# Two half stores in place of one: the first ahead of the DMA transpose, the second behind it

## The chip, the core and the metric

The kernel runs on one core of a Trainium2 chip. The core has five engines that run side by side: TensorE (PE in the profile) multiplies matrices, VectorE (DVE), ScalarE (ACT) and GpSimd (POOL) work on elements, and SyncE (SP) here does nothing but issue transfers. 16 DMA engines move the data between HBM and the on-chip memory SBUF. The engines meet through semaphores. The metric is the device time of one execution in microseconds (us). The kernel before took 1738.57 us (median of three runs, 1736.51 to 1738.71).

## The reference

The input x has 32 images of 512 channels and 56 x 56 pixels in float32. Per image:

```python
xn = gn(x)                                              # 32 groups of 16 channels, mean and variance
f  = relu(einsum('nchw,oc->nohw', xn, W_conv) + b_conv) # 1x1 convolution, 512 -> 128 channels
g  = relu(xn.mean((2, 3)) @ W_conv.T + b_conv)
kern1 = ((g[:, :, None] * wk  + bk ) * wck  + bck ).reshape(N, 128, 5, 5)
kern2 = ((g[:, :, None] * wk2 + bk2) * wck2 + bck2).reshape(N, 128, 3, 3)
o1, o2 = dw_conv(f, kern1, dil=1, pad=2), dw_conv(f, kern2, dil=2, pad=2)
y1, y2 = [einsum('nchw,oc->nohw', o, W_fuse) + b_fuse for o in (o1, o2)]   # 128 -> 256 channels each
out = x + concatenate([y1, y2], axis=1)
```

The depthwise kernels depend on the image, since they are made from its pooled features.

## The kernel before

**Tiling.** An image is cut into seven groups of eight rows (GROUPS, GROUP_ROWS); a group is a chunk of 448 pixels, and the 512 channels are four tiles of 128 partitions. A chunk of x is thus 128 x 4 x 448 float32, 917,504 B. x_ring holds 14 chunks (RING): a chunk is loaded into it, read by several engines, the result is added in place, and it is stored from there. All 224 chunks (CHUNKS) go through the ring, one in each step; a step is named by its group g = 7n + j, image n, row group j.

**One step.** Each engine has its own loop over images with seven steps written out. In step g:
- TensorE does the two depthwise convolutions of group g as matmuls over the transposed features ft (`bands`, lines 905 to 907, into even_bank and odd_bank), then the first 1x1 convolution of group g + 2 (`conv_in`, lines 843 to 845, into f_bank), then the fusing convolution of group g in two channel halves h = 0 and 1 (`fuse`, into y_banks). Each product is made of three matmuls, of a rounded part and its remainder.
- ACT rounds x and the bands, makes f of group g + 2 out of f_bank (L530, L535) and rounds it into fp (L542). fp is a single buffer, so L542 waits until the transpose of the group before has read it (semaphore t_done).
- POOL makes the remainders: of x (L386), and of f (L393), which completes fp and raises fl_ready.
- SP then issues the DMA transpose of fp into ft (`transpose`, L294), called the turn in what follows: 128 x 1792 float16, 458,752 B from SBUF to SBUF. TensorE waits for it (t_done) before the bands of group g + 2.
- DVE makes the remainders of the bands (L763), the statistics of a chunk ten groups ahead (L657, it waits for that chunk's load), and adds y to x_ring (`add_y`, L773), half h = 0 first and then half h = 1, which raises y_added. Half h covers channel tiles h and h + 2. In the steps j = 3 and j = 4 it also does the small work of the next image's normalization.

**SP's order.** SP works its list in order, and all its transfers go out on one queue. In step g it issues: the turn of group g + 2, the store of chunk g - 1 (it waits for both adds of group g, as the last rows of chunk g - 1 are finished by them), the load of chunk g + 12 into the place from which chunk g - 2 was stored (it waits for that store, y_stored). So the order of the transfers is fixed by the order of SP's program, `step` at line 317, and each one waits for all ahead of it to be issued.

**The two ends.** At the start 13 chunks are loaded at once. At the end the last chunk goes out in three pieces (L346 twice, L349 for the last rows), behind the last whole store.

## Time and profile before

| | before |
|---|---|
| median of three runs | 1738.57 us |
| the profiled execution | 1736.14 us |
| its span on the core | 1734.4 us |
| TensorE busy | 1700.6 us, 98% |
| POOL, DVE, ACT busy | 82%, 79%, 73% |
| moved by DMA | 514.49 MB, 297 GB/s over the span |
| share of TensorE in the chain that ended last | 92% |
| granted TensorE clock | 0.999 |

The chain that ended last is followed back from the last instruction, step by step, to what released it. Its shares add up to the span, so the 92% mean that for most of the time the end of the kernel hung on TensorE's own work. The busy share of an engine is something else: an average over the whole span, the start and the end included.

### The profile page before, as it was taken

How to read it: one execution, taken by the hardware profiler on the slowest of the kernel's cores; microseconds unless marked ns; L12 is line 12 of the kernel's file. 1: busy time of each engine (PE TensorE's matmuls, PEld its weight loads, DVE VectorE, ACT ScalarE, POOL GpSimd, SP SyncE). 2: the span in 40 equal slices, each digit the busy share in tenths (PEclk: the TensorE clock that was granted, in tenths of full speed). 3: DMA queues.
4: the chain of work that ended last, by engine and by line, in shares of the span. 5: the costliest groups of instructions: out<-in, count | busy, mean ns of one | idle time of the engine just before them, and what ended most of it. 6: DMA issues, size and time to landing. Idle time of an engine off the chain costs nothing.

```text
span 1734.4 us, 56745 instructions
## 1 busy us (share of the span) xinstructions
PE 1700.6 (98%) x19679; PEld 1572.1 (91%) x19679; DVE 1368.0 (79%) x2376; ACT 1268.2 (73%) x2188; POOL 1422.7 (82%) x1342
## 2 busy tenths in 40 slices
PE   5999999999999999999999999999999999999997
PEld 4889999999999999999999999999999999999997
DVE  7778888778878788888788888788887787887864
ACT  3667777777777777777777777777777777777774
POOL 7778888888888888888888888888888888888883
PEclk9999999999999999999999999999999999999999
DMA  8799999999999999999999999999999999999976
GB/s 296 181 287 304 305 301 307 314 304 304 304 302 308 315 301 307 302 307 314 302 306 302 305 301 315 305 305 302 304 305 314 305 302 306 302 308 314 299 203 201
DMA packets 646547, 514.49 MB, mean 297 GB/s; under 512 B 416768, under 2 KB 646400, under 8 KB 646528
## 3 DMA queue, kind: packets, MB, share of 16 engines
q1 hardware_dynamic: 645664, 513.86, 100.5%
q10 hardware_dynamic: 864, 0.40, 0.1%
q8 instruction: 10, 0.16, 0.0%
q14 instruction: 9, 0.07, 0.0%
HBM read 205.92 MB, written 205.52 MB: 237 GB/s over the span
## 4 chain that ended last, share of the span: by engine, by line
PE 92%; DMA 3%; POOL 1%; ACT 1%; SPq 1%; DVE 1%; issue 0%; DVEq 0%; POOLq 0%; ACTq 0%
PE f_bank L843 11%; PE f_bank L845 10%; PE f_bank L844 10%; PE y_banks L843 10%; PE y_banks L844 10%; PE y_banks L845 10%; PE even_bank L905 7%; PE even_bank L907 7%; PE even_bank L906 7%; PE odd_bank L906 3%; PE odd_bank L907 3%; PE odd_bank L905 3%; DMA ft<-fp 2%; DMA x_ring<-in_x_dram 2%; POOL fp L393 1%; PE y_banks L952 1%
## 5 line engine op out<-in xcount | busy, mean ns | idle before, releaser
L386 POOL TENSOR_TENSOR x_lo<-x_ring,x_hi 128x448 fp32r<-128x448 f32 x896 | 930.0, 1070 | 4.5 <-ACT x_hi L521 4.4
L657 DVE BATCH_NORM_STATS2 stats<-x_ring 128x6 f32 (+1 forms) x896 | 510.3, 615 | 224.7 <-DMA x_ring<-in_x_dram 223.9
L393 POOL TENSOR_TENSOR fp<-f_pair,fp 128x896 f16<-128x896 f32 x223 | 423.5, 1899 | 253.3 <-ACT fp L542 253.3
L773 DVE SCALAR_TENSOR_TENSOR x_ring<-y_banks,bfuse,x_ring 128x896 f32 (+3 forms) x512 | 513.1, 1018 | 41.2 <-PE y_banks L845 40.8
L521 ACT ACTIVATE x_hi<-x_ring 128x448 fp32r (+1 forms) x896 | 465.8, 566 | 0.0
L905 PE MATMUL even_bank<-band_hi,ft 128*128 128x96 f16 (+3 forms) x3136 | 385.9, 202 | 2.9 <-DMA ft<-fp 1.7
L907 PE MATMUL even_bank<-band_hi,ft 128*128 128x96 f16 (+3 forms) x3136 | 386.5, 201 | 0.0
L906 PE MATMUL even_bank<-band_lo,ft 128*128 128x96 f16 (+3 forms) x3136 | 386.2, 202 | 0.0
L843 PE MATMUL f_bank<-x_hi,wn_hi 128*128 128x448 f32 (+1 forms) x896 | 348.2, 389 | 2.6 <-ACT f_pair L530 1.4
L905 PEld LDWEIGHTS even_bank<-band_hi,ft 128*128 128x128 f16 x3136 | 296.7, 98 | 50.5 <-issue 46.1
L845 PE MATMUL f_bank<-x_hi,wn_lo 128*128 128x448 f32 (+1 forms) x896 | 328.6, 367 | 0.0
L844 PE MATMUL f_bank<-x_lo,wn_hi 128*128 128x448 f32 (+1 forms) x896 | 328.3, 366 | 0.0
L843 PE MATMUL y_banks<-o_hi,wfuse_hi 128*128 128x448 f32 x896 | 327.3, 365 | 0.4 <-DVE o_lo L763 0.3
L844 PE MATMUL y_banks<-o_lo,wfuse_hi 128*128 128x448 f32 x896 | 326.4, 364 | 0.0
L845 PE MATMUL y_banks<-o_hi,wfuse_lo 128*128 128x448 f32 x896 | 325.8, 364 | 0.0
L907 PEld LDWEIGHTS even_bank<-band_hi,ft 128*128 128x128 f16 x3136 | 300.2, 98 | 0.6
L906 PEld LDWEIGHTS even_bank<-band_lo,ft 128*128 128x128 f16 x3136 | 300.1, 98 | 0.0
L542 ACT ACTIVATE fp<-f_pair 128x896 f16<-128x896 f32 x224 | 212.5, 949 | 104.3 <-DMA ft<-fp 102.2
L530 ACT ACTIVATE f_pair<-f_bank,bias_f,f_scale 128x448 f32<-128x448 f32 x224 | 162.4, 725 | 153.1 <-PE f_bank L845 151.8
L907 PE MATMUL odd_bank<-band_hi,ft 128*128 128x96 f16 (+1 forms) x1568 | 211.8, 204 | 0.0
L906 PE MATMUL odd_bank<-band_lo,ft 128*128 128x96 f16 (+1 forms) x1568 | 210.1, 204 | 0.0
L905 PE MATMUL odd_bank<-band_hi,ft 128*128 128x96 f16 (+1 forms) x1568 | 208.4, 204 | 0.0
(122 smaller groups left out, 2548.0 us busy)
## 6 DMA issues: line engine op xcount, KB each, us to landing
x_ring<-in_x_dram SPq DMA_DIRECT2D x224, 896.0 KB, 6.3
out_dram<-x_ring SPq DMA_DIRECT2D x223, 896.0 KB, 4.9
ft<-fp SPq DMA_TRANSPOSE x224, 4.1
out_dram<-x_ring SPq DMA_DIRECT2D x2, 336.0 KB, 4.6
wconv_raw<-in_L_conv_W_conv_dram ACTq DMA_DIRECT2D x1, 256.0 KB
out_dram<-x_ring SPq DMA_DIRECT2D x1, 224.0 KB, 4.5
wfuse_raw<-in_L_conv_W_fuse_dram ACTq DMA_DIRECT2D x1, 128.0 KB
taps_row<-in_L_conv_wck_dram ACTq DMA_DIRECT2D x2, 0.0 KB
```

Source lines behind the costliest of these rows:

```text
L386: pool.tensor_tensor(x_lo[:, s, t, 0:CHUNK], x_ring[:, t, bass.ds(at, CHUNK)], x_hi[:, s, t, 0:CHUNK].bitcast(F32), ALU.subtract).then_inc ...
L393: pool.tensor_tensor(fp[:, 1, :], f_all, fp[:, 0, :], ALU.subtract).then_inc(fl_ready, 1)
L521: nc.scalar.activation(x_hi[:, small_slot(j), t, 0:CHUNK], x_ring[:, t, bass.ds(at, CHUNK)], ACT.Copy).then_inc(xh_ready, 1)
L542: nc.scalar.activation(fp[:, 0, :], f_all, ACT.Copy).then_inc(fh_ready, 1)
L657: ins = nc.vector.bn_stats(stats[:, t, bass.ds(BN * k, BN)], x_ring[:, t, bass.ds(at, CHUNK)])
L773: ins = nc.vector.scalar_tensor_tensor(xs, y_halves[:, h, :, lo:hi], bfuse[:, h:h + 1], xs, ALU.add, ALU.add)
L843: nc.tensor.matmul(dst, w[0], m[0], start=start, stop=False)
L844: nc.tensor.matmul(dst, w[0], m[1], start=False, stop=False)
L845: return nc.tensor.matmul(dst, w[1], m[0], start=False, stop=stop)
L905: nc.tensor.matmul(dst, fh, bh, start=fresh and q == 0, stop=False, skip_group_check=True)
L906: nc.tensor.matmul(dst, fh, bl, start=False, stop=False, skip_group_check=True)
L907: ins = nc.tensor.matmul(dst, fl, bh, start=False, stop=q == order[-1], skip_group_check=True)
```

## The change

Each whole store of a chunk becomes two transfers of 128 x 2 x 448 float32, 458,752 B each: half h takes the channel tiles h and h + 2, which is what one add finishes. In step g SP now issues the first half of chunk g - 1 ahead of the turn, as soon as the first add of group g is done; then the turn; then the second half, when the second add is done; then the load. The halves have semaphores of their own (half_stored and y_stored), and a load waits for both halves of the chunk whose place it takes. The last chunk's three pieces stay as they are. The other engines run the same instructions in the same order.

```diff
+        half_stored = [sem(f"half_stored{k}") for k in range(GROUPS)]
...
-            def store(n, j):
+            def store(n, j, h):
 
                 k = group_no(n, j)
-                sp.wait_ge(y_added, Y_START + y_no(k + 1, 1))
+                sp.wait_ge(y_added, Y_START + y_no(k + 1, h))
                 sp.sem_inc(sp_paced, 1)
-                sp.dma_start(out_chunks[k // GROUPS, :, :, bass.ds(k % GROUPS * CHUNK, CHUNK)],
-                             x_ring[:, :, bass.ds((k % RING) * CHUNK, CHUNK)]).then_inc(y_stored[j], 16)
+                sp.dma_start(out_chunks[k // GROUPS, :, h:h + 3:2, bass.ds(k % GROUPS * CHUNK, CHUNK)],
+                             x_ring[:, h:h + 3:2, bass.ds((k % RING) * CHUNK, CHUNK)])\
+                    .then_inc(y_stored[j] if h else half_stored[j], 16)
...
                     sp.wait_ge(y_stored[j - 1], stores_of(n if j > 0 else n - 1))
                     sp.sem_inc(sp_paced, 1)
+                    sp.wait_ge(half_stored[j - 1], stores_of(n if j > 0 else n - 1))
+                    sp.sem_inc(sp_paced, 1)
...
             def step(n, j, plain):
                 g = group_no(n, j)
+                before = (n, j - 1) if j > 0 else (n - 1, GROUPS - 1)
+                if plain or g > 0:
+                    store(*before, 0)
                 if plain or g + CONV_LEAD < CHUNKS:
                     transpose(g + CONV_LEAD, j + CONV_LEAD)
...
                 if plain or g > 0:
-                    before = (n, j - 1) if j > 0 else (n - 1, GROUPS - 1)
-                    store(*before)
+                    store(*before, 1)
                     if plain or 0 < g - 1 < CHUNKS - AHEAD:
                         load_ahead(*before)
```

On SP, in the middle of the loop over images (step j = 2), the kernel before has these rows from one load to the next. The names are destination and source, the numbers the shape of the SBUF side, and in brackets stand the semaphores that are waited for:

```order
L312 DMA x_ring<-in_x_dram 128x4x448
L289 REGISTER_ALU
L294 DMA_TRANSPOSE ft<-fp 128x14x128 [waits fl_ready,windows_read]
L300 ISA
L302 ISA [waits y_added]
L302 ISA
L302 DMA out_dram<-x_ring 128x4x448
L310 ISA
L312 ISA [waits y_stored0]
L312 ISA
L312 DMA x_ring<-in_x_dram 128x4x448
```

The changed kernel has these in the same place, behind the load of the step before:

```order
L303 ISA [waits y_added]
L303 ISA
L303 DMA out_dram<-x_ring 128x2x448
L290 REGISTER_ALU
L295 DMA_TRANSPOSE ft<-fp 128x14x128 [waits fl_ready,windows_read]
L301 REGISTER_ALU
L303 ISA [waits y_added]
L303 DMA out_dram<-x_ring 128x2x448
L312 ISA
L316 ISA [waits y_stored0,half_stored0]
L316 ISA
L316 DMA x_ring<-in_x_dram 128x4x448
```

A transfer of half the size, with a wait for y_added of its own, has come to stand between the load of the step before and the turn; the other half stands where the whole store stood, and the load waits for two semaphores.

At the end of SP's program, the last turn and all that follows, in the kernel before:

```order
L294 DMA_TRANSPOSE ft<-fp 128x14x128 [waits fl_ready,windows_read]
L302 DMA out_dram<-x_ring 128x4x448 [waits y_added] x3
L346 DMA out_dram<-x_ring 128x2x336 [waits y_added] x2
L349 DMA out_dram<-x_ring 128x4x112 [waits y_added]
```

and in the changed kernel:

```order
L295 DMA_TRANSPOSE ft<-fp 128x14x128 [waits fl_ready,windows_read]
L303 DMA out_dram<-x_ring 128x2x448 [waits y_added] x5
L352 DMA out_dram<-x_ring 128x2x336 [waits y_added] x2
L355 DMA out_dram<-x_ring 128x4x112 [waits y_added]
```

Three whole stores have become five halves behind the turn and one ahead of it, and the three pieces of the last chunk follow as before.

## Rows read from the trace of the kernel before

**Rows 1.** Busy time of each engine over the span, from the page.
```profile
PE 1700.6 (98%) x19679; PEld 1572.1 (91%) x19679; DVE 1368.0 (79%) x2376; ACT 1268.2 (73%) x2188; POOL 1422.7 (82%) x1342
```
**Rows 2.** Waits of TensorE, 30 to 140 us: total us, times, longest.
```profile
PE even_bank L905 <- DMA ft<-fp: 1.7, 3, 1.1
PE f_bank L843 <- ACT f_pair L530: 1.4, 1, 1.4
PE f_bank L843 <- POOL wn_lo L412: 1.1, 1, 1.1
PE small_bank L866 <- ACT dev L503: 0.3, 1, 0.3
```
**Rows 3.** Waits over the whole span, of DVE, ACT and SP's queue.
```profile
DVE stats L657 <- DMA x_ring<-in_x_dram: 223.9, 158, 2.6
...
ACT fp L542 <- DMA ft<-fp: 102.2, 174, 2.8
...
SPq L290 <- POOL fp L393: 831.1, 223, 5.8
```
**Rows 4.** Stretches: loop; hole; store, its slow end; load; turn; store alone.
```profile
core 0: us, PE busy (x) PEld busy (x) DVE busy (x) ACT busy (x) POOL busy (x), PEclk, DMA share, GB/s
200.00:400.00 200.00, 200.00 (x2321) 185.37 (x2318) 159.79 (x279) 149.79 (x257) 167.53 (x154) 1.00 1.04 308
824.00:825.25 1.25, 1.25 (x8) 1.16 (x7) 1.15 (x3) 1.01 (x3) 1.25 (x2) 1.00 0.08 30
804.25:805.25 1.00, 1.00 (x7) 0.73 (x6) 1.00 (x2) 0.54 (x2) 0.40 (x1) 1.00 1.02 395
806.00:807.00 1.00, 1.00 (x30) 1.00 (x27) 1.00 (x2) 0.74 (x2) 1.00 (x1) 1.00 0.96 208
807.25:809.25 2.00, 2.00 (x25) 1.91 (x22) 1.26 (x2) 1.78 (x4) 2.00 (x3) 1.00 1.04 387
802.25:803.75 1.50, 1.50 (x9) 1.37 (x8) 0.85 (x2) 0.76 (x2) 1.50 (x3) 1.00 1.15 224
1690.00:1692.00 2.00, 2.00 (x42) 1.78 (x41) 1.80 (x2) 1.40 (x3) 0.51 (x2) 1.00 1.05 401
```
**Rows 5.** Timeline of SP's issues, 800 to 832 us: start, duration, what.
```profile
800.77 1.54 SPq L294 DMA_TRANSPOSE ft<-fp  x1
802.86 0.57 SPq L302 DMA_DIRECT2D out_dram<-x_ring  x1
803.91 0.39 SPq L312 DMA_DIRECT2D x_ring<-in_x_dram  x1
808.02 1.52 SPq L294 DMA_TRANSPOSE ft<-fp  x1
...
815.27 1.54 SPq L294 DMA_TRANSPOSE ft<-fp  x1
...
824.05 1.52 SPq L294 DMA_TRANSPOSE ft<-fp  x1
```
**Rows 6.** Timelines of DVE, ACT, POOL and TensorE, 804 to 814 us.
```profile
804.50 1.13 DVE L773 SCALAR_TENSOR_TENSOR x_ring<-y_banks,bfuse,x_ring 128x896 f32 x1
...
813.71 2.14 DVE L773 SCALAR_TENSOR_TENSOR x_ring<-y_banks,bfuse,x_ring 128x896 f32 x2
...
804.85 0.95 ACT L542 ACTIVATE fp<-f_pair 128x896 f16<-128x896 f32 x1 [0.46 <-DMA ft<-fp]
...
805.97 1.89 POOL L393 TENSOR_TENSOR fp<-f_pair,fp 128x896 f16<-128x896 f32 x1 [1.32 <-ACT fp L542]
...
806.10 0.20 PE L905 MATMUL even_bank<-band_hi,ft 128*128 128x80 f16 x1
```
**Rows 7.** The turn's line, all 224: time from issue to landing.
```profile
DMA to landing us min/median/max: 4.0/4.1/5.6
```
**Rows 8.** The end, 1714 to 1735 us: DVE's last whole adds, SP's last transfer.
```profile
1724.83 2.35 DVE L773 SCALAR_TENSOR_TENSOR x_ring<-y_banks,bfuse,x_ring 128x896 f32<-128x896 f32 x2 [0.75 <-PE y_banks L845]
...
1729.36 1.29 SPq L349 DMA_DIRECT2D out_dram<-x_ring  x1
```

More of the change, by code:

```diff
@@ L351, in _ @@
             for j in range(GROUPS):
+                sp.wait_ge(half_stored[j], stores_of(N - 1 if j < GROUPS - 1 else N - 2))
                 sp.wait_ge(y_stored[j], stores_of(N - 1 if j < GROUPS - 1 else N - 2))
```

## The prediction

> **What bounds the kernel now.** I read the busy shares first: TensorE is busy 98% of the span, the next engine 82% [rows 1]. A share that high can still hide waits, so the waits of TensorE came second: four short ones between 30 and 140 us, 4.5 us together (1.7 + 1.4 + 1.1 + 0.3) [rows 2]; the same view asked for 140 to 1714 us answers with no row at all. A stretch inside the loop agrees: 200.00 us busy out of 200.00 [rows 4]. So from the second image on TensorE is the bound, and its work is the same before and after the change. All the change can do there is to make TensorE wait.
>
> Third, what comes close behind it. DVE waits 223.9 us for loads, ACT 102.2 us for the turn (the DMA transpose of fp into ft) [rows 3]. Both are off the path, but both say that the DMA engines are nearly full: their share is 1.04 from 200 to 400 us [rows 4]. So the next question is how much room the turn has, since it is the only transfer that TensorE waits for directly.
>
> **The turn's loop and its spare.** fp is one buffer, so a turn, the rounding that refills fp, its remainder and the next turn form a ring. In one step: the turn lands and ACT L542 starts at 804.85; POOL L393 runs from 805.97 for 1.89 us [rows 6]; the next turn is issued at 808.02 [rows 5]; it lands 4.1 us later (median; 4.0 to 5.6) [rows 7]. That is 1.12 + 1.89 + 0.16 + 4.1 = 7.27 us. The issues stand 7.25 us apart, and once in an image 8.78 us apart (815.27 to 824.05) [rows 5], because there the ring waits for TensorE. So the ring has 8.78 - 7.25 = 1.53 us to spare per image of seven steps, 0.22 us a step. The turn issued at 800.77 is read by TensorE from 806.10 on, 1.25 us after it landed [rows 6]. **A turn that lands later by under 0.22 us in each step costs nothing; beyond that every excess microsecond is a microsecond of the kernel.**
>
> **The DMA engines' spare.** It is the same size: in each image there is one hole, 824.00 to 825.25, with a share of 0.08 [rows 4]. Elsewhere turn, store and load follow without a gap. Their rates: turn 224 GB/s; store 395 GB/s at first and 208 GB/s at its end, from about 1.3 us after the load behind it was issued (803.91 [rows 5]); load 387 GB/s; a store with no load behind it 401 GB/s [rows 4]. With 458,752 B for a turn and 917,504 B each for a store and a load, one step is turn 2.05, load 2.37, and so store 7.25 - 4.42 = 2.83 us. Alone the store would take 2.29, so the load queued behind it costs the store 0.54 us.
>
> **The change part by part.**
> - *One more issue on SP, ahead of the turn.* SP waits 831.1 us in 223 waits for the turn's data, 3.7 us a step [rows 3], and the new issue (0.57 us for a whole store [rows 5]) falls into this wait. Its condition is the first add of the step: DVE L773 at 804.50 + 1.13 = 805.63 [rows 6], 2.39 us ahead of the turn at 808.02. So it costs nothing in six steps of seven. In the step where DVE also closes an image's statistics the two adds run 813.71 to 815.85 [rows 6]; the first ends near 814.78, 0.49 us ahead of the turn at 815.27. With the issue in between, this turn goes out 0 to 0.5 us later; I take 0.3. It is the very turn that is followed by the 8.78 us gap, so 1.53 us cover it. Cost 0.
> - *The second half behind the turn.* It is issued where the whole store is now. The adds it waits for are done by then (815.85 in the tightest step, where SP has issued the turn at 815.27 + 1.54 = 816.81 [rows 5, 6]). Its bytes start where the store's start, 1.25 us after issue, and last 458,752 B / 401 = 1.14 us. The load's issue comes 1.05 us behind (802.86 to 803.91 [rows 5]), so the slow stretch, which began about 1.3 us after that issue, finds this half over: I take 1.14, bounds 1.14 (never slow) and 2.21 us (all at 208 GB/s).
> - *The first half, behind the load of the step before.* No stretch of the trace has a store right behind a load. Bounds from the nearest rows: 1.14 us at 401 GB/s, 2.21 us at 208 GB/s. I take 1.14 plus half of the 0.54 us that the other neighbourhood costs, 1.41 us, nearer to the fast row, because the load's own bytes are undisturbed by the turn queued behind them (387 GB/s, 807.25 to 809.25, with the turn issued at 808.02).
> - *Sum on the DMA engines, per step:* 2.05 + 1.14 + 2.37 + 1.41 = 6.97 us against 7.25 now; bounds 6.70 and 8.84.
> - *What the turn sees.* From its issue at 0: its bytes 1.3 to 3.35 (landing 4.1), second half to 4.5, load to 6.87, first half to 8.28; the next turn's bytes are due at 7.25 + 1.3 = 8.55. It starts on time, with 0.27 us in hand. With the first half wholly slow it would end at 9.08, 0.53 us late.
> - *One more wait per load, on the first half of the store before.* That transfer was issued a step earlier, so it is over; queued behind the wait is only the load. Cost: one register instruction. The load itself lands some 2 us earlier, since half of the store is no longer ahead of it. That shortens DVE's 223.9 us of waiting, of which none is on the path. Worth 0.
> - *The end.* The last two adds are 1724.83 to 1727.18, and the last transfer is issued at 1729.36 [rows 8]; span 1734.4. Half of the last whole store can now go out behind the first add instead of the second, so up to 1.14 us of queue vanish ahead of the last transfer; if the last issue itself sets the end, nothing does. I take half, 0.6 us. The seven extra waits at the very end are met before the last transfer lands.
>
> Sum: 0 in the loop, about 0 at the start, -0.6 us at the end. The profiled execution took 1736.14 us (span 1734.4), so 1735.5 by its measure; the median of the runs is 1738.57, 2.4 us above it, so 1738.0.
>
> A rule speaks against this. The Trainium skill, in "DMA: Bandwidth & Descriptors", section "Rules for kernel authors", wants transfers of 1 MiB or more and advises against cutting one transfer into two that use the same engines, and its section "Anatomy of one DMA" fits (for the GpSimd path) about 2.0 us fixed plus bytes / 436e9. If the fixed part held the engines, a step would grow by 2.0 us and the kernel by 31 x (7 x 2.0 - 1.53) = 387 us, to 2125 us (an estimate from that page). The trace speaks against it: the rates in neighbouring stretches follow each other with shares of 1.02 to 1.15, so what is fixed in a transfer is passed while others move [rows 4].
>
> **Rivals.**
> - *A, slower: the first half makes the turn late.* Place: the DMA queue between a load and the turn behind it. Price: with the first half wholly at 208 GB/s the turn's bytes start 0.53 us late in each step, 7 x 0.53 - 1.53 = 2.2 us an image, 31 images: 68 us, 1806 us. It decides from 0.22 us of lateness on. For it: the 0.54 us that a store loses today beside a load, and a spare of only 0.22. Against it: the half behind the turn is then freed of that loss.
> - *B, slower: the wait for the first add holds the turn.* Place: SP, the one step in seven with 0.49 us in hand. If the spare of that step were not there, 31 x 0.5 = 15.5 us: 1754. Against it: the gap of 8.78 us behind this very turn.
> - *C, faster: the start and the end give more.* All four waits of the start gone and the whole 1.14 us at the end: 4.5 + 1.1 = 5.6 us, 1733. For it: 1.7 us of these waits are for turns. Against it: the other 2.8 are for ACT and POOL, and a transfer is now put ahead of each turn.
> - *The fixed part of each transfer*, as reckoned above: 2125.
> - *The change has no hold:* the first half would go out no earlier than today. SP's 3.7 us of waiting speak against that; the time would be the same, 1738.6, so it goes with the forecast.
>
> **How the numbers follow.** What a measurement of this kernel can tell from no change is about 0.2%, 3.5 us. Forecast (no change that can be told) 0.70, its own range 1735 to 1742; A 0.12; B 0.05; the fixed part 0.02; C 0.11. So faster 0.11, same 0.70, slower 0.19. The range runs from C's 1733, rounded down to 1732.5, to 1756, which takes in B and the mildest forms of A; most of A and the fixed part stay outside.
>
> **What would show it.** Right: TensorE without a wait after 140 us; the turn still 4.1 us from issue to landing; the long gap between turns still there once an image; DVE's wait for loads well below 223.9 us; the slow stretch of the stores shorter. Wrong: ACT and TensorE waiting for ft in hundreds, the turn's median above 4.3 us, or a first half that moves at about 208 GB/s.

## The result, and the profile after

The changed kernel takes 1883.8 us (median of four runs, 1882.14 to 1890.0), against 1737.54 us for the kernel before on the same chip (1735.97 to 1738.71): a ratio of 1.085, with a 95% interval of 1.0829 to 1.087. The change makes the kernel 146 us slower. The prediction was 1738.0 us, in a range up to 1756: it was wrong.

From the page of the changed kernel, the busy time of each engine, and the two lines of the chain that ended last:

```profile
PE 1731.4 (92%) x19679; PEld 1572.6 (84%) x19679; DVE 1367.8 (73%) x2376; ACT 1231.2 (65%) x2188; POOL 1423.6 (76%) x1342
...
DMA 51%; POOL 23%; ACT 9%; issue 7%; PE 4%; SPq 3%; DVE 2%; POOLq 1%; ACTq 0%; DVEq 0%
DMA ft<-fp 46%; POOL fp L400 19%; ACT fp L549 8%; DMA x_ring<-in_x_dram 5%; POOL x_lo L393 2%; SPq L295 1%; POOL wn_lo L419 1%; ACT x_hi L528 1%; PE y_banks L850 0%; PE y_banks L851 0%; PE y_banks L852 0%; PE f_bank L850 0%; POOLq L392 0%; DVE wn L709 0%; PE f_bank L851 0%
```

TensorE was 98% busy [rows 1] and is now 92%. The chain, once 92% TensorE, now runs through the ring of the turn (ft<-fp 46%, POOL's remainder of f 19%, ACT's rounding 8%). The granted clock is 0.997 (0.999 before), and the mean durations of the costliest groups are those of before within 1% (POOL's remainder of f 1904 ns against 1899): the engines do not work slower, they wait. A stretch of the chain, start, length and piece, with the short pieces between left out, shows the ring closed:

```profile
899.32 1.89 POOL fp L400
...
901.37 4.63 DMA ft<-fp
...
906.02 0.96 ACT fp L549
...
907.15 1.90 POOL fp L400
...
909.21 4.80 DMA ft<-fp
```

One step is 909.21 - 901.37 = 7.84 us here, and it holds nothing but the ring. In the kernel before the same ring had 1.53 us to spare in each image. The waits of the engines over the whole span (total us, times, longest):

```profile
ACT fp L549 <- DMA ft<-fp: 421.2, 209, 3.7
POOL fp L400 <- ACT fp L549: 409.8, 194, 5.5
DVE stats L664 <- DMA x_ring<-in_x_dram: 320.3, 203, 3.2
PEld even_bank L912 <- DMA ft<-fp: 139.1, 161, 2.2
PE even_bank L912 <- DMA ft<-fp: 114.9, 137, 2.0
```

and the waits of SP's queue:

```profile
SPq L291 <- POOL fp L400: 447.8, 223, 5.5
SPq L302 <- DVE x_ring L780: 202.2, 201, 4.3
```

ACT's wait for the turn was 102.2 us, DVE's for loads 223.9 [rows 3]; both have grown. TensorE, which had three waits for the turn in its start [rows 2], has 137 that hold back its matmuls. SP has the new wait for the first add (202.2 us), and its wait for the turn's data has shrunk from 831.1 [rows 3] to 447.8, so together SP waits less than before, because its issues of the turn take longer (below).

The turn's line, with the duration of its issue in ns and the time to landing (min/median/max):

```profile
L295 SPq DMA_TRANSPOSE ft<-fp x224: 1301/2373/3920, 39.1 to 1862.3; - x112
...
DMA to landing us min/median/max: 3.9/4.8/6.6
```

From section 6 of the page, the transfers, KB each, and median us from issue to landing:

```profile
x_ring<-in_x_dram SPq DMA_DIRECT2D x224, 896.0 KB, 6.2
out_dram<-x_ring SPq DMA_DIRECT2D x446, 448.0 KB, 4.0
ft<-fp SPq DMA_TRANSPOSE x224, 4.8
```

The turn lands 4.8 us after its issue instead of 4.1 [rows 7], and issuing it keeps SP for 2.4 us instead of 1.5 [rows 5]. How far that explains the time can be reckoned by the prediction's own rule for the ring, 31 images x (7 steps x lateness - 1.53). Counted from the trace (turns issued between 100 and 1640 us), the mean landing rose from 4.06 to 4.93 us: 31 x (7 x 0.87 - 1.53) = 141 us, of 146 measured. So the question is what makes the turn 0.87 us late in every step.

SP's issues over one step (start, duration, what):

```profile
901.37 2.59 SPq L295 DMA_TRANSPOSE ft<-fp  x1
904.46 0.38 SPq L303 DMA_DIRECT2D out_dram<-x_ring  x1
905.40 0.39 SPq L316 DMA_DIRECT2D x_ring<-in_x_dram  x1
906.48 0.38 SPq L303 DMA_DIRECT2D out_dram<-x_ring  x1
909.21 2.16 SPq L295 DMA_TRANSPOSE ft<-fp  x1
```

A stretch of the loop, and windows over this step, with the columns of [rows 4]:

```profile
200.00:400.00 200.00, 185.50 (x2111) 167.98 (x2110) 145.28 (x248) 132.43 (x237) 152.25 (x138) 1.00 1.06 278
902.50:903.00 0.50, 0.50 (x4) 0.47 (x3) 0.00 (x0) 0.37 (x1) 0.50 (x1) 1.00 1.00 274
903.00:904.00 1.00, 1.00 (x7) 0.93 (x6) 0.68 (x2) 0.97 (x2) 1.00 (x2) 1.00 1.32 100
904.25:905.25 1.00, 1.00 (x20) 0.78 (x19) 1.00 (x3) 0.00 (x0) 1.00 (x2) 1.00 1.27 289
905.50:906.50 1.00, 0.50 (x20) 0.46 (x19) 1.00 (x2) 0.47 (x1) 0.00 (x0) 1.00 1.02 348
906.75:908.50 1.75, 1.75 (x26) 1.69 (x24) 0.92 (x2) 1.75 (x5) 1.36 (x1) 1.00 0.98 189
909.00:911.00 2.00, 2.00 (x12) 1.77 (x11) 0.74 (x2) 1.62 (x3) 2.00 (x3) 1.00 1.03 351
```

The share of the DMA engines is as high as before, 1.06 from 200 to 400 us, but they move 278 GB/s where they moved 308 [rows 4]: they are held and move less. Two places lose. At 906.75, when the second half is over, the load begins at 189 GB/s for 1.75 us. And from 903.00, when the turn has begun, all transfers together move 100 GB/s for a microsecond; then the turn runs at 289. The packets say how (counted from the trace): from 906.75 to 908.50 single packets of the load take up to 1121 ns, against 74 ns at full rate, on some of the 16 engines and not on others, so that the 16 parts of a load end 1.31 us apart (median), where they ended 0.10 us apart before. The turn's first packets run from 902.56 on. At 903.00 two of the 16 engines still work on what stands ahead of the turn, until 903.92. Meanwhile 17 of the turn's packets take 547 to 1021 ns instead of 18, and all of these end between 904.10 and 904.15, 0.2 us after the last engine is through (counted from the trace); from then on the turn runs.

The slow packets can be added up per step and engine over 200 to 1500 us (counted from the trace): what packets of loads and stores take beyond 140 ns comes to 0.58 us (0.02 before), what they take between 74 and 140 ns to 0.31 us (0.69 before), and what turn packets take beyond 118 ns to 0.79 us (0.02 before). That is 0.95 us more than before, and a step has grown by 8.21 - 7.51 = 0.70: the 0.22 us of spare is gone and the rest is paid. Of the 0.95 us only 0.18 lie in the loads and stores; 0.77 lie in the turn, whose packets wait for the engines that are behind. The same is seen in the turn's start. Its first packet runs 1.37 us after its issue, as before (1.31), but the last packet of what stands ahead of it ends 2.71 us after that issue instead of 1.66 (means, counted from the trace). So the first engine comes to the turn on time and the last one comes 1.05 us late.

### The profile page after: what moved, and what is told of

Read it like the earlier page. It is cut to its first block, busy times and chain, and to the rows that moved or that the text cites. A ratio compares the mean times of both kernels' runs of the same rounds, so it can differ in the third digit from the quotient of the medians.

```text
span 1880.4 us, 58013 instructions
## 1 busy us (share of the span) xinstructions
PE 1731.4 (92%) x19679; PEld 1572.6 (84%) x19679; DVE 1367.8 (73%) x2376; ACT 1231.2 (65%) x2188; POOL 1423.6 (76%) x1342
## 4 chain that ended last, share of the span: by engine, by line
DMA 51%; POOL 23%; ACT 9%; issue 7%; PE 4%; SPq 3%; DVE 2%; POOLq 1%; ACTq 0%; DVEq 0%
DMA ft<-fp 46%; POOL fp L400 19%; ACT fp L549 8%; DMA x_ring<-in_x_dram 5%; POOL x_lo L393 2%; SPq L295 1%; POOL wn_lo L419 1%; ACT x_hi L528 1%; PE y_banks L850 0%; PE y_banks L851 0%; PE y_banks L852 0%; PE f_bank L850 0%; POOLq L392 0%; DVE wn L709 0%; PE f_bank L851 0%
## 5 line engine op out<-in xcount | busy, mean ns | idle before, releaser
L664 DVE BATCH_NORM_STATS2 stats<-x_ring 128x6 f32 (+1 forms) x896 | 510.4, 615 | 320.5 <-DMA x_ring<-in_x_dram 320.3
L400 POOL TENSOR_TENSOR fp<-f_pair,fp 128x896 f16<-128x896 f32 x223 | 424.7, 1904 | 409.9 <-ACT fp L549 409.8
L912 PE MATMUL even_bank<-band_hi,ft 128*128 128x96 f16 (+3 forms) x3136 | 399.1, 203 | 117.9 <-DMA ft<-fp 114.9
L914 PE MATMUL even_bank<-band_hi,ft 128*128 128x96 f16 (+3 forms) x3136 | 399.9, 202 | 0.0
L913 PE MATMUL even_bank<-band_lo,ft 128*128 128x96 f16 (+3 forms) x3136 | 399.6, 203 | 0.0
L770 DVE SCALAR_TENSOR_TENSOR o_lo<-even_bank,o_scale,o_hi 128x448 fp32r<-128x448 f32 x224 | 152.6, 681 | 140.4 <-ACT o_hi L552 140.4
L914 PE MATMUL odd_bank<-band_hi,ft 128*128 128x96 f16 (+1 forms) x1568 | 212.6, 205 | 0.0
```

What stands on the lines that cost most here:

```text
L400: pool.tensor_tensor(fp[:, 1, :], f_all, fp[:, 0, :], ALU.subtract).then_inc(fl_ready, 1)
L664: ins = nc.vector.bn_stats(stats[:, t, bass.ds(BN * k, BN)], x_ring[:, t, bass.ds(at, CHUNK)])
L912: nc.tensor.matmul(dst, fh, bh, start=fresh and q == 0, stop=False, skip_group_check=True)
L913: nc.tensor.matmul(dst, fh, bl, start=False, stop=False, skip_group_check=True)
L914: ins = nc.tensor.matmul(dst, fl, bh, start=False, stop=q == order[-1], skip_group_check=True)
```

## The experiments

Four theories stood at the beginning or were formed on the way:
- **P, place:** a store between a load and the turn makes the turn late (the prediction's rival A).
- **S, start of the load:** the first two microseconds of a load are slow and uneven unless enough other bytes stand ahead of it, behind the turn. Half a store isn't enough.
- **C, count:** each further transfer costs the engines something of its own.
- **R, room:** SP's queue of transfers is full, and the turn waits to be taken.

In what follows T is the turn, h0 and h1 are the two halves, W a whole store, L the load; before is T W L, after is h0 T h1 L. Diffs are against the changed kernel unless it is said otherwise. "Rise" is the median against the median of the kernel before on the same chip.

### Both halves behind the turn (T h0 h1 L)

```diff
-                if plain or g > 0:
-                    store(*before, 0)
                 if plain or g + CONV_LEAD < CHUNKS:
                     transpose(g + CONV_LEAD, j + CONV_LEAD)
...
                 if plain or g > 0:
+                    store(*before, 0)
                     store(*before, 1)
```

> The two halves stay two transfers, but both go out behind the turn, then the load; nothing is ahead of the turn. Three theories. P (place): a store that stands between a load and the turn leaves the 16 engines unevenly far, and the turn waits for the last: then the time is that of the kernel before, 1738 us within 0.5%, the turn lands 4.1 us after issue. S (start of the load): a load whose bytes are due 1.3 us after its issue runs its first 2 us at about half rate and unevenly, unless some 3 us of other bytes stand ahead of it; half a store is too short a cover: then also about 1738 us here, since both halves together cover the load as the whole store did. C (count): each transfer has a price of its own on the engines: then slow, 1800 us or more, the turn at 4.5 us or later.

Measured: 1766.94 us, ratio 1.0165 (1.0148 to 1.0182). The mean landing of the turn is 4.20 us, which the ring hides. So of the 146 us, 118 come with the place of the first half and 28 with the cut, or with what the cut moves. TensorE has 5.4 us of waits for ft, so these 28 us are not the turn's:

```profile
DVE stats L663 <- DMA x_ring<-in_x_dram: 308.9, 183, 4.7
```

The loss lies mainly in the step j = 4, where the next image's normalization is made (8.57 us by TensorE's own steps against 7.95 before, counted from the trace). It comes by way of loads that the statistics wait for. How much of it is the second transfer itself, and how much the load, issued 4.04 us behind the turn instead of 3.15, isn't settled by this run; a run further below bears on it.

### One half left out

First the first half alone (h0 T L), then the second alone (T h1 L). The other half is never stored, so its part of the output is missing. The diff is that of the first; the second has h == 1 and y_stored.

```diff
-                sp.dma_start(out_chunks[k // GROUPS, :, h:h + 3:2, bass.ds(k % GROUPS * CHUNK, CHUNK)],
...
+                if h == 0:
+                    sp.dma_start(out_chunks[k // GROUPS, :, h:h + 3:2, bass.ds(k % GROUPS * CHUNK, CHUNK)],
+                                 x_ring[:, h:h + 3:2, bass.ds((k % RING) * CHUNK, CHUNK)])\
+                        .then_inc(half_stored[j], 16)
```

> As the changed kernel, but the second half's transfer is left out (so half of the output is not written): first half, turn, load. The bytes of a step are those of the run with the second half alone, which took 1732 us. P: a store between load and turn makes the turn late even with 1.1 us of bytes less: landing 4.4 us or later and 1760 us or more. S: the load follows the turn directly, its start is wholly uncovered, parts 1 us apart or more; whether the turn is late depends on the spare: 1735 to 1780 us. If the sum of bytes alone decides: 1732 us.

> As the changed kernel, but the first half's transfer, ahead of the turn, is left out (so half of the output is not written); the second half and the load stand behind the turn as before. P: with nothing between the load and the turn the turn lands 4.1 us after issue again and the load's 16 parts land within 0.3 us of each other; about 1738 us. S: the load's start is covered as little as in the changed kernel, so its parts still land over 1 us apart (1.3 us median in the changed kernel); the time may yet be near 1740, since 1.1 us of bytes are gone from each step. C: 1738.

Measured: 1730.16 us, 0.9944 (0.9923 to 0.9965), and 1731.67 us, 0.9959 (0.9943 to 0.9974); the turn lands after 4.01 and 3.99 us. Neither half alone makes the turn late, and with the first half alone a store still stands between load and turn. But both move 1.83 MB in a step instead of 2.29, so they have room that the changed kernel lacks: against P they are only a hint. They also show what relief of the DMA engines brings to this kernel where a fifth of the bytes is gone: 0.4 to 0.6%.

With the first half alone nothing stands between the turn and the load, so the load's start can be seen without a store beside it. The windows of one step (T issued at 804.59, L at 806.56):

```profile
808.00:808.50 0.50, 0.50 (x4) 0.47 (x3) 0.45 (x3) 0.47 (x2) 0.50 (x1) 1.00 0.84 74
808.50:809.00 0.50, 0.50 (x5) 0.46 (x4) 0.50 (x3) 0.39 (x2) 0.04 (x1) 1.00 0.80 179
809.00:809.50 0.50, 0.50 (x4) 0.36 (x2) 0.50 (x3) 0.50 (x1) 0.00 (x0) 1.00 0.85 280
809.50:810.00 0.50, 0.50 (x13) 0.42 (x12) 0.50 (x1) 0.50 (x2) 0.00 (x0) 1.00 0.97 351
810.00:811.00 1.00, 1.00 (x29) 1.00 (x26) 1.00 (x2) 0.79 (x2) 0.97 (x1) 1.00 1.03 398
811.75:812.75 1.00, 1.00 (x18) 0.98 (x15) 0.17 (x2) 0.39 (x1) 1.00 (x2) 1.00 1.01 378
```

The turn's packets end at 808.1 (counted from the trace). From there the load moves 74, 179, 280 and 351 GB/s in successive half microseconds and only then 398. In these 2 us it moves 442 kB, for which 398 GB/s needs 1.11 us: about 0.9 us are lost. The share stays at 0.80 to 0.97 all the while: the engines have packets that take long. The last row is the first half, issued 4.19 us behind the load: full rate at once. But it begins in a nearly empty queue (a share of 0.14 from 811.25 to 811.50), not right behind the load's packets.

### The load ahead of the second half (h0 T L h1)

```diff
-                    store(*before, 1)
                     if plain or 0 < g - 1 < CHUNKS - AHEAD:
                         load_ahead(*before)
+                    store(*before, 1)
```

> Order first half, turn, load, second half: the same transfers as the changed kernel, the load now directly behind the turn. S: the load's start is covered by the turn's last microsecond at best, so the load is still uneven and slow at its start; at least as slow as the changed kernel, 1880 us or more. P: two halves now stand between the load and the turn, at least as slow as the changed kernel too, 1880 to 1950. C: 1880.

Measured: 1901.54 us, 1.093 (1.0895 to 1.0965); the turn lands after 5.07 us. With no cover at all the load costs more than with half a store. But all of the store now also stands between load and turn, so P is not yet excluded.

### A quarter ahead, three quarters behind

```diff
+                tiles = slice(1, CT) if h else slice(0, 1)
```

> The first transfer is channel tile 0 alone (a quarter of the chunk), ahead of the turn; the other three tiles go out behind it, then the load. S: 1.7 us of store cover most of the load's start, so the load's parts land within about 0.5 us of each other and the time falls most of the way back, under 1780. P: a store still stands between load and turn, of half the size: about half of the loss, 1800 to 1830, the load's parts still about 1 us apart. C: as the changed kernel, 1880.

Measured: 1801.6 us, 1.0356 (1.0324 to 1.0388); the turn lands after 4.48 us. S's number (under 1780) was missed; P's (1800 to 1830) was met. The loss falls steadily with the bytes that stay behind the turn, but so does what stands ahead of it. These runs can't tell P from S: the two have to be separated at equal transfers.

### The same transfers, covered and uncovered

Both kernels move the same bytes in the same four transfers: a turn, a whole store, a half store to a spare place in HBM, and a load of two tiles of the four. (Half of x is thus not loaded, and the output isn't the reference's.) Covered is h T W L: half a store stands between load and turn as in the changed kernel, but a whole store stands ahead of the load. Uncovered is T L W h.

```diff
+                if h == 0:
+                    sp.dma_start(spare_chunks[:, :, bass.ds((k % RING) * CHUNK, CHUNK)],
+                                 x_ring[:, 0:3:2, bass.ds((k % RING) * CHUNK, CHUNK)]).then_inc(half_stored[j], 16)
+                    return
...
+                tiles = slice(0, CT if isinstance(k, int) and k == 0 else 2)
+                sp.dma_start(x_ring[:, tiles, bass.ds((m % RING) * CHUNK, CHUNK)],
+                             x_chunks[m // GROUPS, :, tiles, bass.ds(m % GROUPS * CHUNK, CHUNK)])\
```

and, in the uncovered one alone, the order of SP:

```diff
-                if plain or g > 0:
-                    store(*before, 0)
...
-                    store(*before, 1)
                     if plain or 0 < g - 1 < CHUNKS - AHEAD:
                         load_ahead(*before)
+                    store(*before, 1)
+                    store(*before, 0)
```

> As the changed kernel with the first half ahead of the turn (written to a spare place in HBM), but behind the turn the whole chunk is stored, and the load behind it brings only two of the four channel tiles (so the output of the other two is not that of the reference). The bytes of a step are the same, 2.29 MB, and the load's start is covered by a whole store. S: the load starts evenly, its 16 parts land within 0.3 us, the turn lands near 4.1 us, about 1738 to 1760 us. P: a store still stands between the load and the turn, so the engines come to the turn unevenly and it lands 4.5 us or later, 1800 us or more.

> The transfers of the run that covered a half-size load by a whole store (1746 us): turn, whole store, a load of two channel tiles, and a half store to a spare place; here only their order is another: turn, load of two tiles, whole store, half store to the spare place (the output of the two tiles not loaded is again not that of the reference). In both orders a store stands between the load and the turn, and the bytes are the same. S (what stands ahead of the load decides): the load's start is uncovered, 1800 us or more, the turn landing 4.4 us or later. If it is the store behind the load that costs, or if a load of half the size has too little of a start to cost anything: 1740 to 1760 us.

Measured: covered 1745.56 us, 1.0032 (1.0021 to 1.0043); uncovered 1823.01 us, 1.0484 (1.0467 to 1.0502). TensorE's waits for ft, covered:

```profile
PE even_bank L918 <- DMA ft<-fp: 2.9, 9, 0.7
```

and uncovered:

```profile
PE even_bank L917 <- DMA ft<-fp: 62.7, 113, 1.9
```

P falls as it was stated: a half store between load and turn costs 0.3% here, where the load is covered. C falls as the main cause: there are four transfers in both. One number of the expectation was missed: the parts of the covered load still end 0.65 us apart, where at most 0.3 was expected.

The pair has two limits. The load is half as long as in the changed kernel, and the order changes two things at once: a store that no longer stands ahead of the load stands behind it, so that half a store is between load and turn in the covered run and one and a half in the uncovered one. The rates, averaged over the steps from 200 to 1500 us and counted from the trace, speak for the load's start. Uncovered, the load begins with 78, 53, 68 and 157 GB/s in its first four quarters of a microsecond, and the whole store behind it then runs at 400 to 408 GB/s from end to end. Covered, it is the same store whose packets slow down, to 190 to 210 GB/s from 2 to 3 us after the load's issue. The slow stretch moves with the load's beginning, and a store has none of its own.

### The kernel before with store and load exchanged (T L W)

Against the kernel before:

```diff
-                    store(*before)
                     if plain or 0 < g - 1 < CHUNKS - AHEAD:
                         load_ahead(*before)
+                    store(*before)
```

> The kernel before with the store and the load of a step exchanged: turn, load, whole store. No transfer more, all transfers of their old size, nothing issued ahead of the turn on SP. S (a load whose start is not covered by a store ahead of it holds the DMA engines longer and leaves them uneven): the load follows the turn directly, so the loss of the changed kernel appears without any split: 1850 us or more, the turn landing later than 4.5 us. C (it is the number of transfers): 1738 to 1760 us.

Measured: 1951.54 us, 1.1231 (1.1212 to 1.125). Nothing is cut here, and no transfer is added: the order of two transfers alone makes more than the whole loss. TensorE's wait for ft:

```profile
PE even_bank L905 <- DMA ft<-fp: 181.3, 203, 1.9
```

and the turn in section 6 of its page:

```profile
ft<-fp SPq DMA_TRANSPOSE x224, 5.3
```

The turn lands 5.30 us (mean) after issue; by the ring's rule that is 222 us, measured are 214.

### The load between the halves (T h0 L h1)

The cycle is that of the changed kernel, but the first half is issued together with the others instead of waiting on SP ahead of the turn.

```diff
-                if plain or g > 0:
-                    store(*before, 0)
...
-                    store(*before, 1)
+                    store(*before, 0)
                     if plain or 0 < g - 1 < CHUNKS - AHEAD:
                         load_ahead(*before)
+                    store(*before, 1)
```

> Order turn, first half, load, second half: in the queue the same cycle as in the changed kernel (half, load, half, turn), but nothing is issued ahead of the turn's wait; the half between the load and the turn is issued right behind the load, some 2 us earlier than there. S: half a store covers as little as before: 1860 to 1900 us. If what costs is the early issue of a half by itself, or its wait for the first add ahead of the turn: near the two halves behind the turn, 1767 us.

Measured: 1881.28 us, 1.0829 (1.0807 to 1.085), as the changed kernel. So neither SP's wait for the first add nor the moment of the half's issue plays a part. What the two kernels share is the cycle of transfers in the queue, with half a store between turn and load.

### The load issued later, whole store (T W L)

Twice against the kernel before, with a wait on another engine ahead of the load:

```diff
                     if plain or 0 < g - 1 < CHUNKS - AHEAD:
+                        sp.wait_ge(xl_ready, CT * (g + ROUND_LEAD) + CT)
+                        sp.sem_inc(sp_paced, 1)
                         load_ahead(*before)
```
```diff
                     if plain or 0 < g - 1 < CHUNKS - AHEAD:
+                        sp.wait_ge(gf_ready, g + ROUND_LEAD + 1)
+                        sp.sem_inc(sp_paced, 1)
                         load_ahead(*before)
```

> The kernel before, with one wait more: SP issues the load only when GpSimd has finished the step's four remainders of x, about 0.9 us later than before (4.0 us after the turn's issue in place of 3.1). Whole store, nothing ahead of the turn, no transfer more. S (start of the load): the load's bytes are due just when the store ends, so its start is no longer covered; it should cost as much as the two halves behind the turn, which delayed the load by the same 0.94 us: about 1767 us, and the turn's line shows issues of 2 us and more. C (count of transfers) and P (place ahead of the turn): nothing of theirs is changed, 1738 us within 0.3%.

> The kernel before, the load's issue held back until ScalarE has finished L535 of the step, about 1 us later than before (the earlier run of this kind moved it by 0.25 us only and cost 0.6%). Whole store, nothing ahead of the turn, no transfer more. S: as the two halves behind the turn, which delayed the load by 0.85 us and cost 1.65%: 1760 to 1780 us. C (each transfer has a price of its own): under 1750 us.

Measured: 1750.17 us, 1.0059 (1.0037 to 1.0081), and 1742.08 us, 1.0034 (1.0023 to 1.0045). The first missed its aim: the load moved by 0.2 us only (3.33 us behind the turn, median, against 3.15), not by 0.9, so it is no test. Its 10 us lie in the step j = 4 as well (8.29 us against 7.95, counted from the trace), but what makes 0.2 us cost that much stays open. The second moved it by 0.8 us (3.95). S had expected 1760 to 1780 there and was wrong, and C's number (under 1750) was met: a whole store still covers the load when 0.8 us less of it is left. It also bears on the first experiment: a load that is as late as there (4.04) costs 5 us with one whole store and 28 us with two halves, so some 20 us of those 28 go with the cut. How the cut costs them stays open.

### Another queue

The first half issued by ScalarE on its own queue:

```diff
-                if plain or g > 0:
-                    store(*before, 0)
...
+                if not isinstance(g, int) or g > 1:
+                    first_half(n, j - 2) if j > 1 else first_half(n - 1, GROUPS + j - 2)
                 act.wait_ge(even_done, g + 1)
```

> As the changed kernel, but the first half is issued by ScalarE on its own queue, behind its first two roundings of x in the step, about 1.3 us ahead of the turn's issue; on SP's queue stand turn, second half, load. R (room in SP's queue: the turn's 1792 descriptors have no room while load and first half still stand in the same queue, so its issue is held, 1.53 to 2.37 us median): the turn's issue is back at about 1.55 us, it lands near 4.1 us, under 1790 us. If what delays the turn is that the 16 engines are unevenly far, whatever queue the first half is on: landing 4.7 us or later, 1850 us or more.

Measured: 1870.2 us, 1.0745 (1.0701 to 1.0789). SP's queue has one transfer less, and the turn still lands after 4.87 us: R falls.

Then the load alone on ScalarE's queue. At first in the changed kernel:

```diff
-                    if plain or 0 < g - 1 < CHUNKS - AHEAD:
-                        load_ahead(*before)
...
+                if not isinstance(g, int) or 0 < g - 1 < CHUNKS - AHEAD:
+                    load_ahead(*((n, j - 1) if j > 0 else (n - 1, GROUPS - 1)))
```

> All transfers of the changed kernel, its first half ahead of the turn included; only the load is issued by ScalarE on its own queue, between its last rounding of x and L530, about 1.8 us behind the turn's issue in place of 3 to 4.4, so its bytes are due while the turn's last bytes and the whole second half still move. S (start of the load): the start is covered again; the load starts evenly and most of the loss goes: 1740 to 1790 us, the turn's issue near 1.55 us and its landing near 4.2. If what costs is that a store stands between load and turn, or the number of transfers: 1850 us or more.

Measured: 2468.43 us, 1.4185 (1.4152 to 1.4218). This experiment was badly built. ScalarE runs ahead of SP, so its load waited for stores that SP had yet to issue, and ScalarE's own work stood behind it:

```profile
ACT f_pair L536 <- issue: 935.1, 174, 6.5
```

It says nothing on the theories. A run with the place mended in the changed kernel gave no result. The mended place, a step later, was run in the kernel before:

```diff
-                    if plain or 0 < g - 1 < CHUNKS - AHEAD:
-                        load_ahead(*before)
...
+                if not isinstance(g, int) or 0 < g - 2 < CHUNKS - AHEAD:
+                    load_ahead(*((n, j - 2) if j > 1 else (n - 1, GROUPS + j - 2)))
```

> The kernel before with the load alone moved to ScalarE's queue, at the same place. S: the load was covered already and TensorE is the bound: 1738 us within 0.4%, either way. Over 1.5% slower would say that a second queue, or the issue on ScalarE, has a price of its own.

Measured: 2104.23 us, 1.2125 (1.208 to 1.2169), far from the expectation. ScalarE's issue in one step:

```profile
1002.36 0.39 ACTq L552 DMA_DIRECT2D x_ring<-in_x_dram  x1
```

SP's next issue:

```profile
1003.32 2.88 SPq L295 DMA_TRANSPOSE ft<-fp  x1
```

TensorE's wait for ft over the span, and a wait of ScalarE that the kernel before doesn't have:

```profile
PE even_bank L917 <- DMA ft<-fp: 271.3, 155, 4.1
...
ACT bias_f L512 <- DMA out_dram<-x_ring: 73.9, 26, 3.1
```

The load goes out 0.96 us ahead of the turn and both move at once; the turn then lands after 6.1 us (median). A queue of its own doesn't take the load out of the turn's way. Not all of the 21% is this: in 26 of the 32 images ScalarE, which now has to wait for a store before it issues the load, is held up ahead of its own work. The Trainium skill, in "DMA: Bandwidth & Descriptors", section "Issuing engines are not separate DMA queues", says that transfers started by different engines end up on the same 16 DMA engines and interleave there, and that a second issuer saves only issue time. The two runs agree that the transfers still get in each other's way: the turn lands after 4.87 us with the half on ScalarE's queue and after 6.1 us with the load on it.

### All together

Mean landing of the turn and spread of the load's parts are counted from the traces; "by the ring" is 31 x (7 x (landing - 4.06) - 1.53), at least 0.

| order | landing | parts of a load apart (median) | by the ring | measured rise |
|---|---|---|---|---|
| T W L (before) | 4.06 | 0.10 | 0 | 0 |
| T W L, load 0.8 later | 4.08 | 0.16 | 0 | 5 |
| T h0 h1 L | 4.20 | 0.15 | 0 | 28 |
| h T W L, load of two tiles | 4.24 | 0.65 | 0 | 5 |
| quarter T, three quarters, L | 4.48 | 0.78 | 44 | 63 |
| T L W h, load of two tiles | 4.71 | 0.77 | 94 | 84 |
| h0 T h1 L, h0 from ScalarE | 4.87 | 1.28 | 128 | 130 |
| T h0 L h1 | 4.92 | 0.70 | 139 | 144 |
| h0 T h1 L (after) | 4.93 | 1.31 | 141 | 146 |
| h0 T L h1 | 5.07 | 0.89 | 172 | 163 |
| T L W | 5.30 | 0.83 | 222 | 214 |

From about 4.4 us on the turn's landing gives the time within 20 us, mostly within 10. With whole loads the landing grows as the bytes between turn and load shrink: a whole store, three quarters, half, none. What is taken from there stands between the load and the next turn, so these rows alone don't say which side acts. The spread of the parts goes with the loss but is no measure of it. What the landing follows is the last engine: in all eleven orders the turn lands 2.1 to 2.4 us after the last packet of what stands ahead of it, and that packet ends 1.66 us after the turn's issue in T W L, 2.71 us in h0 T h1 L and 3.17 us in T L W (means over 200 to 1500 us, counted from the traces). In T L W the first engine is late too, with the turn's first packet 2.26 us after issue.

## Why the prediction was wrong, by its own steps

**What bounds the kernel, and the ring's spare: right.** TensorE was the bound, the change could only make it wait, and the turn is the only transfer that it waits for directly. The spare of 0.22 us a step, and the price beyond it, give 141 us of the 146.

**The sum on the DMA engines: the step that failed.** The forecast went by 6.97 us for a step, with bounds of 6.70 and 8.84; the measured step is 8.2, inside the bounds but far from the value taken. The sum failed in two ways.

First, it misread a row. The stretch at 208 GB/s at the end of the store [rows 4] was booked as a loss of the *store* beside a load, 0.54 us. From this the prediction concluded that a half which is over when the load begins has no slow stretch, and put down 1.14 us for it. The half was indeed over in time (348 GB/s in 905.50 to 906.50), as that step said. But the slow stretch didn't go with it: it is the *load's* beginning, and it came out from behind the store as 189 GB/s for 1.75 us. In the kernel before, the store's packets fill that time, at up to 138 ns each instead of 74 (counted from the trace), and the parts of the load end even. The load's term, 2.37 us, was read from a load that had its beginning behind it. So the sum holds 0.27 us of slow packets, half of the 0.54, where loads and stores measured 0.58 + 0.31 = 0.89 us.

Second, it reckoned the 16 engines as one. Its term for the turn, 2.05 us, has nothing for waiting, and turn packets held beyond 118 ns measured 0.79 us a step. This is the larger part: against the kernel before, loads and stores cost 0.18 us more and the turn 0.77. Spread evenly over the engines, the 0.18 would be below the spare of 0.22 us (an estimate from these counts).

**The first half behind the load: open.** 1.41 us were taken because a store behind a load might be slow. With the first half alone it moves 378 GB/s, which is 1.21 us, but there it begins in a nearly empty queue. In the changed kernel it is issued 1.08 us behind the load, and from 2.25 to 3.75 us after the load's issue 285 GB/s are moved, against 346 without a half behind it (T h1 L; averages over the steps from 200 to 1500 us, counted from the traces). Whether this is the half's doing isn't isolated.

**What the turn sees: wrong.** "It starts on time, with 0.27 us in hand" holds for the first engine only (1.37 us after issue, 1.31 before); the last one comes to the turn 1.05 us later than before. And the turn is held on the others until the last of them is through what stands ahead (903.00 to 904.00 at 100 GB/s). By this reading an uneven load is paid a second time, with 0.77 us a step more in turn packets.

**The load lands earlier: wrong.** It was to land 2 us earlier and to shorten DVE's wait "well below 223.9 us". That wait is 320.3 us. From its own issue the load takes 6.2 us, about as before (6.3), and it is issued later behind the turn: it lands 9.8 us after the turn's issue instead of 9.4 (medians, counted from the traces).

**SP: right.** The new wait is met in time to cost nothing: without it (T h0 L h1) the time is the same.

**Rivals.** A's outcome came, the turn late in every step, but by another mechanism, and at 0.87 us instead of 0.53 (146 instead of 68 us). P, which is A as a theory, got 5 us in the covered run. The rival of a fixed part in each transfer, 387 us, came out neither in size nor as the main cause: cutting the store, with the later load that goes with it, cost 28 us, exchanging two uncut transfers 214. The Trainium skill's advice in "DMA: Bandwidth & Descriptors", section "Rules for kernel authors", not to make two transfers, on disjoint halves of the partitions, that share the same engines, pointed the right way for these halves by channel tile too; the cut with both halves behind the turn cost 1.65% (1.48 to 1.82).

**What is shown and what is not.** Shown: the order of the transfers decides, at equal bytes and equal count (5 against 84 us, 0 against 214); it acts through the turn's landing, which follows the last engine; a load right behind the turn begins slowly and unevenly. Argued from the rates, and not isolated: that it is the missing cover ahead of the load and not the bytes behind it, since at equal bytes one can't be changed without the other. For the cover speaks that the kernel with half a store behind the load lost 146 us with half a store ahead of the load, and 5 us with a whole one ahead and the load half as long. Not shown: why a load begins slowly, why the turn is held until the last engine is through, and how the cut costs its 20 us. No run here found an order that beats the kernel before.

## What to carry to other kernels

A slow stretch in which two transfers overlap belongs to neither until one has been seen alone: look for a place where each begins with nothing beside it, or make one, before the loss is given to the one that happens to be moving bytes. In a full DMA queue put the large store right ahead of the load, so that the load's beginning lies behind bytes that are ready to go, and don't cut that store to start half of it earlier. Where a transfer that many wait for follows a load, look at how far apart the load's parts end and when the last engine comes to the transfer that is waited for, not only at the share of the DMA engines, which stayed above 1 here while the rate fell by a tenth.

## What the runs showed of the hardware that was not expected

- A load from HBM with nothing between it and the turn took about 2 us to reach its rate: 74, 179, 280, 351 and then 398 GB/s; a half store that began in a nearly empty queue had 378 GB/s at once.
- The order of a store and a load on one queue was worth 12% of this kernel (1951.5 against 1737.2 us), with the same three transfers.
- The DMA transpose nearly stood still while two of 16 engines were still busy ahead of it (100 GB/s of both together, single packets of the transpose 547 to 1021 ns instead of 18), and moved 289 GB/s afterwards. Its issue kept SP for 2.4 us (median) instead of 1.5, and for 2.8 in T L W, so here the length of that issue was itself a sign that the engines were behind.
- A load issued on a second queue 0.96 us ahead of the transpose made it land after 6.1 us instead of 4.1.
